# Sort steps of a graph kernel: one operand of the minima and maxima read from a copy in PSUM

**Profiler page.** One profiled execution on the slowest core, in us unless ns is written; L12 is line 12 of the kernel. 1 busy time (PEld: TensorE's weight loads), 2 busy tenths in 40 slices (PEclk: granted clock), 3 DMA queues, 4 the chain that ended last, 5 costly groups with the idle time before them and its releaser, 6 DMA issues.

```text
span 3796.9 us, 49819 instructions
## 1 busy us (share of the span) xinstructions
PE 2556.2 (67%) x8581; PEld 1569.0 (41%) x8581; DVE 2067.1 (54%) x5714; ACT 1254.1 (33%) x3899; POOL 2729.2 (72%) x2760
## 2 busy tenths in 40 slices
PE   3766767676766767677666667866667676667655
PEld 2434444444444444444444435433333343334334
DVE  8767787876666666666676653232313222222236
ACT  4354443443343434334333413221222221222223
POOL 3467777777777777777777767777777777777760
PEclk8888887888888788877788877988888888888878
DMA  4133333334444434444444433221211221211246
GB/s 159 45 100 107 107 105 105 104 108 111 110 112 111 111 110 113 112 112 111 112 111 112 123 104 104 59 44 40 44 40 44 45 44 40 44 40 44 45 134 230
DMA packets 183445, 346.78 MB, mean 91 GB/s; under 512 B 50076, under 2 KB 115813, under 8 KB 183248
## 3 DMA queue, kind: packets, MB, share of 16 engines
q0 software_dynamic: 111008, 238.19, 25.4%
q1 hardware_dynamic: 70976, 105.23, 7.8%
q10 hardware_dynamic: 1264, 1.11, 0.1%
HBM read 284.17 MB, written 60.17 MB: 91 GB/s over the span
## 4 chain that ended last, share of the span: by engine, by line
POOL 46%; DMA 23%; issue 18%; SPq 4%; DVE 4%; PE 4%; ACT 1%; POOLq 0%; DVEq 0%; ACTq 0%
POOL big L676 27%; DMA gathered<-h_d,big 22%; POOL gathered L661 19%; SPq L509 4%; PE ps L922 1%; ACT junk L725 1%; DMA weights<-y_d 1%; PE ps L1001 1%; PE ps L1078 1%; DVE big L1127 0%; DVE big L1117 0%; POOL big L693 0%; DVE big L1665 0%; DVE big L1128 0%; DVE big L1118 0%
## 5 line engine op out<-in xcount | busy, mean ns | idle before, releaser
L661 POOL DMA_INDIRECT gathered<-h_d,big x1564 | 1582.3, 1012 | 488.2 <-issue 324.4
L1001 PE MATMUL ps<-gathered,mid 128*128 x3512 | 1316.4, 512 | 604.1 <-SPq L506 399.7
L676 POOL DMA_INDIRECT big<-tab_d,big x1073 | 1018.5, 949 | 327.0 <-issue 327.0
L1001 PEld LDWEIGHTS ps<-gathered,mid 128*128 128x128 f32 x3512 | 743.8, 234 | 990.2 <-issue 854.0
L1039 PE MATMUL ps<-late,weights 128*128 128x512 f32 (+1 forms) x832 | 413.0, 648 | 383.5 <-ACT gathered L848 376.4
L1398 DVE TENSOR_TENSOR big<-big,ps 128x280 f32 x878 | 387.7, 442 | 513.5 <-PE ps L1001 501.2
L805 ACT ACTIVATE oh_hi<-digit_axis,big 128x64 bf16<-128x64 f32 x1024 | 349.2, 341 | 662.4 <-PE ps L1007 661.7
L1514 DVE COPY big<-edge_idx 128x30 int32 x33 | 6.8, 205 | 795.3 <-DMA big<-tab_d,big 795.3
L1375 DVE SCALAR_TENSOR_TENSOR mid<-ps,big,step_rows 128x256 f32<-128x256 f32 x878 | 414.5, 472 | 8.7 <-DVE late L1251 0.3
L1048 PE MATMUL ps<-weights,gathered 128*128 128x256 f32 x1568 | 391.5, 392 | 39.2 <-ACT gathered L848 39.2
L1039 PEld LDWEIGHTS ps<-late,weights 128*128 128x128 f32 x832 | 167.5, 216 | 605.7 <-ACT gathered L848 406.9
(11 more groups left out here) (302 smaller groups left out, 2029.2 us busy)
## 6 DMA issues: line engine op xcount, KB each, us to landing
gathered<-h_d,big POOLq DMA_INDIRECT x1564
y_d<-mid SPq DMA_DIRECT2D x48, 512.0 KB, 2.8
big<-tab_d,big POOLq DMA_INDIRECT x1073, 2.3
sums_d<-big SPq DMA_DIRECT2D x35, 360.0 KB, 2.4
weights<-y_d SPq DMA_DIRECT2D x12, 1024.0 KB, 10.4
h_d<-gathered SPq DMA_DIRECT2D x25, 280.0 KB, 2.2
xT_d<-gathered SPq DMA_DIRECT2D x25, 256.0 KB, 2.0
big<-in_x SPq DMA_DIRECT2D x3, 2048.0 KB, 10.5
```

What stands on the lines that cost most here:

```text
L661: nc.gpsimd.indirect_dma_start(gathered[:, n % RING, t, :], None, h_d[:, :], bass.IndirectOffsetOnAxis(ap=tile_cols[c][:, at:at + 1], axis ...
L676: nc.gpsimd.indirect_dma_start(edge_ring[:, g, q, :], None, tab_d[:, :], bass.IndirectOffsetOnAxis(ap=gat_slot[:, g, q:q + 1], axis=0)).th ...
L1001: last = nc.tensor.matmul(ps_step[k % PRING], onehot[:, k % RING, t, :], flat[:, bass.ds(slot + t * DX, DX)], start=(t == 0), stop=(t == W ...
```

**Starting point.**

| | us |
|---|---|
| time, median of 3 (lowest to highest) | 3795.61 (3793.43 to 3799.54) |
| profiled execution: its time | 3798.62 |
| profiled execution: its span | 3796.9 |
| GpSimd busy | 2729.2 (72%) |
| TensorE matmuls busy | 2556.2 (67%) |
| DVE busy | 2067.1 (54%) |
| ScalarE busy | 1254.1 (33%) |

**Task.**

```python
x = x + gnn(layernorm(x), [src, dst])       # 6250 nodes x 256, 200000 edges
x = x + moe(layernorm(x), edge_index)       # 131072 edges, 4 experts, top 2
# gnn: h = xn @ W + b; out = segment_sum(h[dst], src)
# moe: graph attention over the edges gives scores of 4 experts per node;
#      softmax of the top 2 weighs gelu(xn @ W1[e] + b1[e]) @ W2[e] + b2[e]
```

**Change tried.** Each low or high step of the second chunk's and the router's sort now takes the upper element of each pair from `shadow`, 576 columns of PSUM. ScalarE copies the upper halves there (`shade`), after DVE has signalled the step before (`sort_stepped`) or after its own copies of a turn; DVE waits for the copy (`shaded`) and then takes the minimum and the maximum (`shaded_step`). The lower halves are read in SBUF, and both results are written to SBUF, as before. A sort step now also takes a step of the main loop for itself (`at += 1`). The first chunk's sort is as it was.

```diff
@@ place()
                     where.append((at, net, entry))
+                    if entry[0] in ("low", "high"):
+                        at += 1
...
+            if entry[0] in ("low", "high"):
+                ACT_AT[made_at[0]].append((net, ("shade", made_at[1], entry)))
+            if entry[0] in ("keys", "end", "flip", "low", "high"):
+                made_at = at, entry[0] == "end"
+        shadow = ps[:, 0:T_W["route"] // 2]
+
+        def upper_halves(net, which):
+            kind, cur, d, *_ = which
+            frm, width = sortbuf[net][cur], T_W[net] if kind == "low" else WIDTHS[net]
+            whole = width // (2 * d) * 2 * d
+            rest = max(width - whole - d, 0)
+            pieces = []
+            if whole:
+                pieces.append((shadow[:, 0:whole // 2].rearrange("p (b d) -> p b d", d=d),
+                               frm[:, 0:whole].rearrange("p (b s d) -> p b s d", s=2, d=d)[:, :, 1, :]))
+            if rest:
+                pieces.append((shadow[:, whole // 2:whole // 2 + rest], frm[:, whole + d:whole + d + rest]))
+            return pieces
...
@@ ScalarE
+            def shade(net, turned_before, which):
+                if turned_before:
+                    act.wait_ge(turn_copied, turns_done[0])
+                else:
+                    steps_seen[0] += 1
+                    act.wait_ge(sort_stepped, steps_seen[0])
+                for to, frm in upper_halves(net, which):
+                    last = nc.scalar.activation(to, frm, ACT.Copy)
+                last.then_inc(shaded, 1)
...
                 for net, entry in ACT_AT[k]:
                     if entry[0] == "save":
                         reload_keys()
+                    elif entry[0] == "shade":
+                        shade(net, *entry[1:])
...
@@ DVE
+            def shaded_step(net, which):
+                kind, cur, d, *mirror = which
+                frm, to, width = sortbuf[net][cur], sortbuf[net][1 - cur], WIDTHS[net]
+                shades[0] += 1
+                dve.wait_ge(shaded, shades[0])
+                last = None
+                for hi, thi in upper_halves(net, (kind, 1 - cur, d)):
...
+                    if mirror and mirror[0]:
+                        hi, thi = hi[:, :, ::-1], thi[:, :, ::-1]
+                    V.tensor_tensor(tlo, lo, hi, ALU.min)
+                    last = V.tensor_tensor(thi, lo, hi, ALU.max)
...
+                done(last)
...
+                    elif kind == "flip":
+                        sort_step(net, entry)
+                        dve.sem_inc(sort_stepped, 1)
                     else:
-                        sort_step(net, entry)
+                        shaded_step(net, entry)
+                        if FOLLOWED[net, id(entry)]:
+                            dve.sem_inc(sort_stepped, 1)
```

More of the change, by code:

```diff
@@ L326, in gnn_ffn_kernel @@
         sort_ready, turned, turn_copied = s("sort_ready"), s("turned"), s("turn_copied")
+        sort_stepped, shaded = s("sort_stepped"), s("shaded")
         bias_ready, bias_split, bias_in = s("bias_ready"), s("bias_split"), s("bias_in")
@@ L433, in gnn_ffn_kernel @@
         DVE_AT, PE_AT, ACT_AT = ([[] for _ in range(STEPS)] for _ in range(3))
+        states = [(net, entry) for _, net, entry in SIDE if entry[0] in ("keys", "begin", "flip", "low", "high", "tiles", "save")]
+        FOLLOWED = {(net, id(entry)): after[1][0] in ("low", "high") for (net, entry), after in zip(states, states[1:])}
+        made_at = None
         for at, net, entry in SIDE:
@@ L715, in turn_copies @@
                     nc.scalar.activation(to[0:left, 1024:1152], bank(7)[0:left, 0:P], ACT.Copy).then_inc(turn_copied, 1)
+            steps_seen = [0]
+            def shade(net, turned_before, which):
[7 more added lines that the diff above has]
+                last.then_inc(shaded, 1)
             def count_signs(q):
@@ L1092, in done @@
                 dve.wait_ge(vec, n[0])
-            turns_done = [0]
+            turns_done, shades = [0], [0]
+            def shaded_step(net, which):
[5 more added lines that the diff above has]
+                for hi, thi in upper_halves(net, (kind, 1 - cur, d)):
+                    at = frm[:, 0:T_W[net] if kind == "low" else width // (2 * d) * 2 * d]
+                    if len(thi.shape) == 3:
+                        whole = at.shape[1]
+                        lo = at.rearrange("p (b s d) -> p b s d", s=2, d=d)[:, :, 0, :]
+                        tlo = to[:, 0:whole].rearrange("p (b s d) -> p b s d", s=2, d=d)[:, :, 0, :]
+                    else:
+                        whole = at.shape[1]
+                        lo, tlo = frm[:, whole:whole + thi.shape[1]], to[:, whole:whole + thi.shape[1]]
+                    if mirror and mirror[0]:
+                        hi, thi = hi[:, :, ::-1], thi[:, :, ::-1]
+                    V.tensor_tensor(tlo, lo, hi, ALU.min)
+                    last = V.tensor_tensor(thi, lo, hi, ALU.max)
+                if kind == "high":
+                    whole = width // (2 * d) * 2 * d
+                    alone = slice(whole + max(width - whole - d, 0), min(whole + d, width))
+                    if alone.start < alone.stop:
+                        last = V.tensor_copy(to[:, alone], frm[:, alone])
+                done(last)
             def sort_step(net, which):
@@ L1420, in _ @@
                         chunk_tiles(1)
-                    elif kind == "keys" and net == "second":
-                        dve.wait_ge(raw_in[1], 64)
-                        chunk_keys(1)
                     elif kind == "keys":
-                        route_keys()
+                        if net == "second":
+                            dve.wait_ge(raw_in[1], 64)
+                            chunk_keys(1)
+                        else:
+                            route_keys()
+                        dve.sem_inc(sort_stepped, 1)
                     elif kind == "save":
@@ L1429, in _ @@
                         route_flags()
-                    else:
-                        sort_step(net, entry)
+                    elif kind == "flip":
+                        sort_step(net, entry)
+                        dve.sem_inc(sort_stepped, 1)
+                    else:
+                        shaded_step(net, entry)
+                        if FOLLOWED[net, id(entry)]:
+                            dve.sem_inc(sort_stepped, 1)
                 if k - PRING > STEP_FROM[1]:
```

**Predicted.** GpSimd, issuing two gathers of 128 rows per window, was taken to set the pace. At most 97 us, less perhaps 6 us kept and another 8 us in the first chunk, gave 83 us saved: 3713 us, range 3690 to 3755.

**Outcome.** Run time went down by 1.7%.

The kernel took 3733.57 us (median of 4 runs, 3730.54 to 3734.16) against 3795.69 us before: a ratio of 0.9832, 95% interval [0.9816, 0.9847], or 62 us less.

The account below looks back on a forecast made before the run.

Parts of the forecast that it names:

- At most 97 us of stretch: Main loop's gather issues: 62 ns excess on each of 1564, about 97 us; keys, flips, lays and tables keep perhaps 6 us.
- the round 0.95 us: GpSimd's gather issues: the undisturbed length of one, against which the mean of 1.012 us was set.
- the operand in SBUF is what stretches an issue: Issues under sort minima and maxima with both operands in SBUF take 1.29 us; beside an addition with one in PSUM, 0.95.
- DVE's instructions keep their length: DVE's sort steps: a PSUM operand costs no time; 280 elements with it 0.45 us, 576 without 0.75 us, same slope.
- ScalarE's copies take about 0.66 us each: ScalarE gets 342 copies, 226 us in all, off the path if they run beneath DVE's spread and addition (0.9 us).
- The way to a slower kernel: Copies behind work waiting for PE, 1.5 us exposed on the first chunk's 171 steps: about 3850 us; chance of slower 0.07.
- 8 us lost in the first chunk: First chunk: DVE, busy 270 of 354 us, also waits for copies while GpSimd is 8% quicker; 8 us off the saving.

**Why the prediction was right in its mechanism and short in one term.**

The prediction was a saving of 83 us, 3713 us with a range of 3690 to 3755; measured were 62 us and 3733.57 us.

**The main cause is what was argued: GpSimd's gather issues, which pace the main loop, were held up by DVE's minima and maxima with both inputs in SBUF, and an input in PSUM does not hold them.** The mean issue fell from 1012 to 949 ns, 98.2 us over 1564 issues. When the upper halves were read in SBUF again, with copies and waits kept, the mean was 1009 ns and the time 3791.54 us; with the maxima alone reading them there it was 976 ns and 3753.21 us.

- *At most 97 us of stretch, of which 6 us would stay with the key, flip and table instructions.* Nearly right in both parts. Against the median of 946 ns, which both kernels share, the 1564 issues were stretched by 102.8 us before and by 4.6 us after, a fall of 98.2 us where 91 us were forecast; the round 0.95 us had made the first part 6 us too small. Issues longer than 1 us fell from 316 to 20, and most of the 20 lie under the flips and the instructions that make keys and tables, as the forecast had it.
- *That the operand in SBUF is what stretches an issue.* Right, but the row that was read for it did not show it: the undisturbed issue taken as the comparison began 0.02 us ahead of DVE's addition, and with only the maxima reading both inputs in SBUF, issues that began within 0.02 us of a maximum went undisturbed too. It takes issues that begin well inside the instruction. In the kernel before, 245 began 0.10 to 0.50 us into a minimum or maximum, and all of them took 1.04 to 1.46 us.
- *DVE's instructions keep their length, ScalarE's copies take about 0.66 us each and run beneath other work.* Right: 730 ns for each minimum and maximum, 650 ns for a copy, and 7.7 us of DVE waiting for copies in the whole run. The length had been forecast from two instructions of different width, one with a PSUM operand and one without, which do not show that both have one slope; that was argued, and came true. The way to a slower kernel, copies exposed by 1.5 us each, did not come about; the longest such wait was 0.8 us.
- *8 us lost in the first chunk because DVE is well filled there and waits for copies.* This is the step that was mis-sized: the loss was 33.5 us of new idle time of GpSimd, 18 waits of 0.46 to 4.26 us, and not through copies, for which DVE waited 4.8 us from 400 to 840 us. Every turn of the sort (the transposition by TensorE) stands in TensorE's program three steps of the main loop ahead of the step at which DVE begins it, so TensorE waits for DVE, turns, does its product, and DVE waits for that. With long issues this loop had slack: with the change in place but the upper halves read in SBUF again (1009 ns), TensorE waited 68 us at the turns and GpSimd's idle time stayed at 488.4 us. With 949 ns it became the pacer between about 400 and 840 us. Moving the turn later in TensorE's program, and DVE's end of it one step later, gave back 33.4 us of idle time and took the kernel to 3698.69 us, so nearly all of the 98.2 us had been there to be had. Which of the two moves gave it is open.

The trace before held the warning: TensorE waited 33.6 us (17.3 + 16.3) for DVE at the turns, and waits of TensorE on DVE beside waits of DVE on TensorE can be a loop with little slack, which busy shares (DVE 342 of 440 us from 400 to 840 us) don't show. The change's own waits and placing then doubled these waits to 68 us, as the run with the upper halves in SBUF shows; whether the old placing would have cost GpSimd anything with short issues was not tried.

On the hold itself, the Trainium skill, page "SBUF — State Buffer", section "Who interferes with whom", says that a DVE instruction with two SBUF inputs contends with a GpSimd instruction that reads SBUF. Its section "Summary: rules for kernel authors" says that of two such instructions the second to issue is blocked until the first finishes. The traces agree: with only the maxima reading their upper halves in SBUF again, an issue, which takes its row numbers from SBUF, ended 0.81 to 0.83 us after the end of a maximum that it began 0.10 to 0.50 us into, and took at most 0.97 us when it began so in a minimum with one input in PSUM. Only where both began within some 0.03 us of each other did the issue mostly go ahead of a maximum that the trace shows as begun first.

**What to carry to other kernels.**

When GpSimd paces a kernel by issuing indirect DMAs, look at the spread of the issue's duration, not its mean, and at which DVE instructions lie over the long ones; an operand moved to PSUM was worth 58 us here (3791.54 to 3733.57 us) with DVE's busy time unchanged, at the price of a copy on an engine with time to spare. Before counting the whole gain, follow what waits for what in the next loop (here DVE, TensorE's turn, DVE) at the new pace: DVE was busy for 78% of the stretch in which that loop was full. An instruction that waits for another engine should stand in its own engine's program no earlier than its use needs; here, moving the turn later (together with DVE's end of it) was worth 35 us.

**What the runs showed of the hardware.**

- The hold is sharp and works both ways: with the minima reading a copy in PSUM and only the maxima reading both inputs in SBUF, all 91 issues begun 0.10 to 0.50 us into a maximum with two SBUF inputs ended 0.81 to 0.83 us after it (1.03 to 1.45 us instead of 0.95 us). Of the 14 issues begun less than 0.04 us after a maximum, ten went undisturbed, and their maxima took 0.77 to 0.82 us; the other four took 1.51 to 1.54 us, and their maxima 0.72 to 0.75 us.
- The number of SBUF inputs is not all that counts: a flip, which reads one operand in SBUF, held an issue to 1.21 us, 0.82 us past its own end (1075.20 + 0.44 us), with the change in place:

```profile
1075.20 0.44 DVE L1170 TENSOR_SCALAR big<-big 128x544 f32<-128x544 f32 x1
1075.25 1.21 POOL L686 DMA_INDIRECT gathered<-h_d,big  x1 [0.30 <-issue]
```

- ScalarE's reads of SBUF and writes to PSUM did not touch the issues: with 342 copies of 650 ns added, the mean issue was 949 ns, and of the 165 issues begun under a copy none took over 1 us.
- DVE paid nothing for an operand in PSUM at these widths (mostly 544 and 576 columns): 729 to 730 ns for the minima with it, 735 ns with both in SBUF.
